# FP4 weights decoded four codes to a word instead of one, with the casts on ScalarE and the order around the MLP rearranged

## The diff under test

ScalarE casts the 384 int32 codes of a step to bytes (`pack`). VectorE's three operations then run on words that hold four codes: a shift by 4 into the other half of `code` for the low nibbles, and a shift-and-mask and a join over both halves (192 words in all, where it was 384). GpSimd reads the two halves of `code` as FP8 side by side, no longer every fourth byte. Step 4 is decoded during QKV too; VectorE's subtraction of step 2 and GpSimd's product of step 3 come earlier in their engines' order, GpSimd's subtraction of step 3 later, behind the second front's normalization. Idle products (`keep_clock`): two more after the last keys, five instead of four after the transposes.

```diff
-        code0, at = place("code0", [P, 3, P], I32, at)
-        code1, at = place("code1", [P, 3, P], I32, at)
+        code0, at = place("code0", [P, 2, 3 * P // 4], U32, at)
+        code1, at = place("code1", [P, 2, 3 * P // 4], U32, at)
-        field, at = place("field", [P, 3, P], I32, at)
+        field, at = place("field", [P, 2, 3 * P // 4], U32, at)
...
@@ TensorE @@
+            pe.wait_ge(S["k_done"], NG * KC)
+            keep_clock(2)
             pe.wait_ge(S["f_lo"], 4)
             for U in range(2 * NG):
                 attention_turn(U)
-            keep_clock(4)
+            keep_clock(5)
...
@@ ScalarE @@
+            def pack(step):
+                act.wait_ge(pk_loaded[step % RING], step // RING * 16 + 16)
+                if step >= 2:
+                    act.wait_ge(S["dq_w"], step - 1)
+                act.activation(code[step % 2][:, 1, :].bitcast(U8), pk[step % RING][:].rearrange("p m c -> p (m c)"),
+                               ACT.Copy).then_inc(S["dq_pack"], 1)
...
             keys(0, 0)
+            pack(0)
             queries(0, 0)
+            pack(1)
             keys(0, 1)
             front(2)
             front(3)
             queries(0, 1)
             dequant_hi(0)
+            pack(2)
+            dequant_hi(1)
+            pack(3)
             keys(1, 0)
-            dequant_hi(1)
             queries(1, 0)
+            pack(EARLY)
+            dequant_hi(2)
             keys(1, 1)
             queries(1, 1)
-            dequant_hi(2)
...
             front(FB + 1)
+            pack(AHEAD)
...
                 if EARLY <= n + AHEAD - 1 < FC:
                     dequant_hi(n + AHEAD - 1)
+                if n + AHEAD + 1 < FC:
+                    pack(n + AHEAD + 1)
...
@@ VectorE @@
             def codes_spread(step):
-                pks, cd = pk[step % RING], code[step % 2]
-                dve.wait_ge(pk_loaded[step % RING], step // RING * 16 + 16)
-                if step >= 2:
-                    dve.wait_ge(S["dq_w"], step - 1)
-                dve.scalar_tensor_tensor(cd[:], pks[:], 12, pks[:], ALU.logical_shift_left, ALU.bitwise_or) \
-                    .then_inc(S["dq_f"], 1)
+                cd = code[step % 2]
+                dve.wait_ge(S["dq_pack"], step + 1)
+                dve.tensor_scalar(cd[:, 0, :], cd[:, 1, :], 4, None, ALU.logical_shift_left).then_inc(S["dq_f"], 1)
...
-                dve.tensor_scalar(field[:], cd[:], 2, 0x1C1C, ALU.logical_shift_right, ALU.bitwise_and) \
+                dve.tensor_scalar(field[:], cd[:], 2, 0x1C1C1C1C, ALU.logical_shift_right, ALU.bitwise_and) \
...
-                dve.scalar_tensor_tensor(cd[:], cd[:], 0x8080, field[:], ALU.bitwise_and, ALU.bitwise_or) \
+                dve.scalar_tensor_tensor(cd[:], cd[:], 0x80808080, field[:], ALU.bitwise_and, ALU.bitwise_or) \
...
             codes(0)
+            codes(1)
             front_lo(2)
             front_lo(3)
-            codes(1)
             v_sum(0, 0)
             v_sum(0, 1)
             codes(2)
+            dequant_lo(1)
             codes(3)
-            dequant_lo(1)
+            codes(EARLY)
+            dequant_lo(2)
...
             front_norm(FB + 1)
-            dequant_lo(2)
-            codes(EARLY)
             front_lo(FB + 1)
...
@@ GpSimd @@
-                low = cd[:].bitcast(FP8).rearrange("p m (c e) -> p m e c", e=4)
                 for nib in range(2):
-                    last = pool.tensor_tensor(w[:, :, nib, :], low[:, :, 1 - nib, :], sc[s][:], ALU.mult)
+                    values = cd[:, nib, :].bitcast(FP8).rearrange("p (m c) -> p m c", m=3)
+                    last = pool.tensor_tensor(w[:, :, nib, :], values, sc[s][:], ALU.mult)
...
             dequant(2)
+            dequant(3)
             pool.wait_ge(S["col_tot"], 1)
             pool.tensor_tensor(colrn[:], coltot[:, 0:4], neghalf[:], ALU.pow).then_inc(S["col_rn"], 1)
-            dequant(3)
             updates(UA)
             front(FB)
+            front(FB + 1)
+            pool.wait_ge(S["f_xn"], FB + 2)
             dequant_lo(EARLY - 1)
-            front(FB + 1)
             dequant(EARLY)
```

More of the change, by code:

```diff
@@ L21 @@
 U32 = mybir.dt.uint32
+U8 = mybir.dt.uint8
 FP8 = mybir.dt.float8e4
@@ L234, in build_program @@
                  "u_turned u_stats u_mv u_var u_rstd u_shift u_off u_added x_shifted end_mean end_centred end_added "
-                 "proj k_copied k_done v_done q_done dq_f dq_code dq_w dq_hi dq_lo dq_lo_v col_tot col_rn col_rnkq col_c scaled scaled_act "
+                 "proj k_copied k_done v_done q_done dq_pack dq_f dq_code dq_w dq_hi dq_lo dq_lo_v col_tot col_rn col_rnkq col_c scaled scaled_act "
                  "pre_ready up_ready act_done hid_ready hid_hi hid_lo down_done acc_copied "
```

## What the kernel has to compute

```python
x = x + ln(attn0(ln(x)))   # qkv = x@W+b; q, k normalized over the sequence; q * sum(k*v)
x = x + ln(ffn0(ln(x)))    # Wd @ (gelu(Wg x) * (Wu x)), MLP_DIM 2048
x = x + ln(attn1(ln(x)))   # 16 heads, linear attention
x = x + ln(ffn1(ln(x)))    # 8 experts, top 2

# Wg, Wu, Wd of ffn0 come as codes: an int32 holds two 4-bit codes (values 0 to 31)
low, high = W_packed & 15, W_packed >> 4 & 15
W = LUT[stack(low, high)] * scales   # LUT: 0 .5 1 1.5 2 3 4 6 and the same with a minus sign
```

## The kernel as it stood

| | before |
|---|---|
| time, median of 3 runs | 288.92 us (288.67 to 288.97) |
| profiled execution: its time / span of the slowest core | 288.35 us / 286.3 us |
| PE busy | 259.8 us (91%) |
| DVE busy | 194.1 us (68%) |
| ACT busy | 116.2 us (41%) |
| POOL busy | 103.7 us (36%) |
| DVE's share of the chain that ended last | 22% |

### Its profile

The page is one execution under the profiler, slowest core; times in us unless marked ns, Lnnn a source line. Parts: engine busy times, 40 slices in busy tenths (PEclk is TensorE's granted clock), DMA queues, the critical chain, the costliest instruction groups (busy, mean ns, idle before and its releaser), DMA issues.

```text
span 286.3 us, 4005 instructions; the slowest of 8 cores (285.6 to 286.3 us)
## 1 busy us (share of the span) xinstructions
PE 259.8 (91%) x1433; PEld 215.7 (75%) x1433; DVE 194.1 (68%) x401; ACT 116.2 (41%) x198; POOL 103.7 (36%) x131
## 2 busy tenths in 40 slices
PE   6699396999999999999999999999998779999991
PEld 4588275977877887888888988898887448768891
DVE  3859979899999985625895424379645884553545
ACT  2377631333443433514414336553435601633412
POOL 2236663767878784002390004404101144100002
PEclk9689868999999999999999999999999999999997
DMA  6932110111322001300000075000000000000002
GB/s 146 260 120 86 55 56 0 56 55 57 110 78 90 0 2 60 124 2 0 0 2 1 0 219 201 0 2 1 0 2 0 0 1 2 0 0 2 0 0 73
DMA packets 8466, 13.35 MB, mean 47 GB/s; under 512 B 1376, under 2 KB 7536, under 8 KB 8192
## 3 DMA queue, kind: packets, MB, share of 16 engines
q1 hardware_dynamic: 8448, 13.11, 14.7%
HBM read 12.58 MB, written 0.52 MB: 46 GB/s over the span
## 4 chain that ended last, share of the span: by engine, by line
PE 57%; DVE 22%; issue 8%; POOL 7%; ACT 3%; DMA 2%; SPq 1%; DVEq 0%; POOLq 0%
PE ps L330 18%; PE ps L332 16%; PE ps L331 16%; POOL weight L1333 5%; DVE code L910 4%; DVE field L915 4%; PE ps L346 2%; DVE hl L1025 2%; DMA bq<-bqkv 2%; PE ps L571 1%; DVE code L922 1%; DVE xl L867 1%; DVE hid L1019 1%; DVE xn L859 1%; ACT xh L645 1%
## 5 line engine op out<-in xcount | busy, mean ns | idle before, releaser
L330 PE MATMUL ps<-xl,wfh 128*128 128x512 f32 (+1 forms) x136 | 54.1, 397 | 3.9 <-DVE hid L1019 2.4
L332 PE MATMUL ps<-xh,wfl 128*128 128x512 f32 (+1 forms) x136 | 52.6, 386 | 0.0
L331 PE MATMUL ps<-xh,wfh 128*128 128x512 f32 (+1 forms) x136 | 52.3, 385 | 0.0
L1333 POOL TENSOR_TENSOR weight<-code,sc 128x384 f32<-128x384 fp8e4 x32 | 39.4, 1250 | 17.4 <-DVE code L922 17.4
L718 ACT ACTIVATE hh<-hid 128x512 fp32r<-128x512 f32 x32 | 20.2, 632 | 49.5 <-DVE hid L1019 49.5
L1025 DVE TENSOR_TENSOR hl<-hid,hh 128x512 fp32r<-128x512 f32 x32 | 30.3, 947 | 14.7 <-ACT hh L718 14.7
L330 PE MATMUL ps<-wfl,hh 128*128 128x256 f32 x128 | 36.5, 285 | 0.8 <-issue 0.7
L331 PE MATMUL ps<-wfh,hh 128*128 128x256 f32 x128 | 36.2, 283 | 0.0
L332 PE MATMUL ps<-wfh,hl 128*128 128x256 f32 x128 | 36.1, 282 | 0.0
L1019 DVE TENSOR_TENSOR hid<-hid,ps 128x512 f32<-128x512 f32 x32 | 21.7, 677 | 18.9 <-PE ps L332 13.5
L330 PEld LDWEIGHTS ps<-xl,wfh 128*128 128x128 f32 x136 | 26.3, 194 | 9.9 <-DVE hid L1019 4.1
(11 more groups left out here) (183 smaller groups left out, 569.6 us busy)
## 6 DMA issues: line engine op xcount, KB each, us to landing
pk<-packed SPq DMA_DIRECT2D x16, 192.0 KB, 2.6
sc<-scales SPq DMA_DIRECT2D x16, 192.0 KB
w1raw<-w SPq DMA_DIRECT2D x1, 1408.0 KB, 8.4
w2raw<-w SPq DMA_DIRECT2D x1, 1408.0 KB, 12.2
x<-x_in SPq DMA_DIRECT2D x4, 256.0 KB, 5.4
wcraw<-wl SPq DMA_DIRECT2D x1, 1024.0 KB, 6.5
waraw<-wqkv SPq DMA_DIRECT2D x3, 256.0 KB, 6.0
out<-x SPq DMA_DIRECT2D x2, 256.0 KB, 2.4
```

What stands on the lines that cost most here:

```text
L330: pe.matmul(dst, ah, bl, start=start and k == 0, stop=False, skip_group_check=not group_check)
L331: pe.matmul(dst, ah, bh, start=False, stop=False, skip_group_check=not group_check)
L332: last = pe.matmul(dst, al, bh, start=False, stop=stop and k == n - 1, skip_group_check=not group_check)
L1333: last = pool.tensor_tensor(w[:, :, nib, :], low[:, :, 1 - nib, :], sc[s][:], ALU.mult)
```

## Measured

Run time went down by 3.3%.

The changed kernel takes 279.13 us (median of 4 runs, 278.94 to 279.86) against 288.85 us before: 0.9669 times, 95% interval 0.965 to 0.9687, so 9.7 us less. The profiled execution took 279.86 us; the slowest core's span is 277.7 us (core 3), the median core's 276.0 us. Executions in a slower state, in which one die ran longer than the other at a lower granted clock, are left out of all times and ratios here: three of the six with the order as before, and one each with the old decode, with the old idle products and with two operations more in either place.

The account below looks back on a forecast made before the run. VectorE's chain was taken to bound the kernel up to the MLP, VectorE and GpSimd its decoding steps. Gains of 4.5 us in the MLP and 4.0 us ahead, 8.5 us off 288.9, gave 280.4 us (276.5 to 285).

Parts of the forecast that it names:

- 4.5 us in the MLP: MLP decoding steps: gain counted from shorter VectorE words and faster GpSimd products, out of at most 6.2 us.
- 4.0 us ahead of it: Before the MLP: 1 us from short norm operations, 1.5 us from the normalization, 1.5 us from fronts and clock.
- The step that held: MLP up to 110.1 us: VectorE (48.4 of 51.6 us busy) and GpSimd (40.8) set the pace, not TensorE.
- a possible 6.2 us: MLP: what would go if all eleven decoding steps ran at 4.13 us instead of 4.69 us.
- as GpSimd stays fairly full: MLP decoding steps: the reason for counting 4.5 us of gain instead of 6.2 us.
- VectorE's words a quarter as long: MLP decoding: words a quarter as long were to leave little of VectorE's share in the chain of waits.
- GpSimd's pair of products of 1.94 us: MLP decoding: GpSimd's products should come nearer to the 1.94 us a pair takes where VectorE is quiet.
- right that they stay: Ahead of the MLP: despite casts (0.5 us each) and a conversion before ScalarE's last queries, column totals come when they did.
- The forecast's way to a slower kernel: ScalarE: casts wait for GpSimd's weights, delaying the last key and query copies and each gelu; 290 us, slower chance 0.04.
- The short column operations: After the column totals: GpSimd no longer works on step 3 beside VectorE's short norm operations, 1 us gained.
- The normalization gave 1.5 us: First front: normalization beside GpSimd's subtraction should fall from 2.21 us to its later twin's 0.74 us, gaining 1.5 us.
- the emptier way between the two fronts and the clock: Before the MLP: no conversion or decode between the last two fronts, and TensorE's clock falling less, together 1.5 us.

Follow-up runs that it names:

- two operations more in either place: Changed kernel plus two unneeded VectorE operations in each decoding MLP step, right behind the join (285.03 us) or right ahead of it (284.65 us).

## Afterwards

### Why the prediction was right

The forecast was 280.4 us (276.5 to 285) as the sum of two gains, 4.5 us in the MLP and 4.0 us ahead of it; 279.13 us was measured.

Both gains came out larger, by 1.25 and 0.7 us, so the sum doesn't hold by errors that cancel.

**The MLP: right mechanism, size too small.** The step that held: the MLP's decoding steps ran at the pace of VectorE and GpSimd, not of TensorE, and words of four codes free VectorE. This is the main cause of the gain. The MLP went from 135.5 to 129.75 us, and with the old decode alone put back it took 135.5 us again (the whole kernel 288.9 us, since what the order then saved ahead of the MLP was lost to later column totals and behind the MLP). How the gain divides between the two engines is only in part shown. Before, the chain of waits in the decoding stretch ran 31% over VectorE's three operations and 25% over GpSimd's products. Added VectorE work alone is enough for most of it: two operations that nothing needs, 0.55 us each in every decoding step, about the 1.18 us that the decode had lost, made the MLP 134.2 us, while one made it 130.3 us. GpSimd's reading is worth less: bytes four apart instead of side by side, with all else kept, made it 130.9 us. The forecast counted 4.5 of a possible 6.2 us "as GpSimd stays fairly full"; that term was too small. GpSimd's product fell from 1346 to 1059 ns, it is busy 37.9 of 52.4 us, and TensorE has no gap left in the decoding stretch: 5.75 us came, all that there was to get. The 6.2 us took 4.13 us, the mean of the later steps, as TensorE's pace; with TensorE busy 129.24 of 129.7 us a step of the MLP takes 4.19 us.

Two readings of the forecast were off without harm. It had VectorE's words a quarter as long, which would leave little of its share; only the shift has a quarter (96 of 384), the other two operations have half, and 1.39 of 2.57 us a step stayed. And it took GpSimd's pair of products of 1.94 us as one beside a quiet VectorE; it stood beside VectorE's short norm operations, which waited for it. In the changed kernel's MLP the pair takes 2.12 us on average.

Part of VectorE's relief is fewer collisions. With GpSimd quiet the three operations took 0.55 + 0.36 + 0.56 = 1.47 us before and 0.20 + 0.26 + 0.36 = 0.82 us after; in the MLP they took 2.57 and 1.39 us. So of the 1.18 us about 0.65 are less work and 0.53 less time lost beside GpSimd (part of it came back in VectorE's subtraction, 948 to 1440 ns). The same shift-and-mask on 192 words takes 0.26 us when GpSimd is quiet and 0.85 us beside its product; the join takes 0.35 us, and 0.80 us on average where two added operations stand ahead of it. The normalization that stood beside a GpSimd subtraction of 1.80 us took 2.21 us, 0.74 us alone; a shift of 0.20 us that began 0.77 us into a subtraction of 1.85 us took 1.15 us and ended 0.07 us after it. The Trainium skill, "SBUF — State Buffer", "Who interferes with whom", says that VectorE and GpSimd share one pair of ports: a VectorE instruction that needs it (in a two-port mode, or with two inputs in SBUF against a GpSimd instruction that reads there) and a GpSimd instruction exclude each other, the first holding the pair for its whole instruction while the other is blocked. These rows are near that; in which mode an instruction ran, none of them shows.

**The column totals: right that they stay, nearly.** Casts and a conversion stand before ScalarE's last queries, the casts at 0.52 us each where 0.5 us had been estimated without a measured one, and the totals came 0.4 us later in the median, less than the cores differ (29.7 to 31.9 us). The forecast's way to a slower kernel was that the casts wait on ScalarE for GpSimd's weights. Ahead of the MLP one cast does, that of step 4, for 0.87 us on the profiled core. In the MLP's decoding stretch ScalarE's conversions wait for GpSimd for 8.0 us in all on core 0 (17.7 us before), the longest 1.7 us, but TensorE has no gap there, so it costs nothing; ScalarE is busy 28.3 of 52.4 us.

**From the totals to the MLP: 4.0 us forecast, 4.7 us measured.** The short column operations no longer collide (0.80 and 0.85 us became 0.16 us each): on core 0 the scaling begins 2.02 instead of 3.20 us after the totals, 1.2 us, where 1 us was forecast. The normalization gave 1.5 us, as forecast. The rest, forecast at 1.5 us for the emptier way between the two fronts and the clock, gave 2.0 us. With the old order put back this leg grew by 2.9 us, with the old idle products by 0.2 to 0.3 us on six cores and 1.1 to 1.2 us on two, and with the old decode by 0.7 us. So the order carries most of it; about 0.8 of the 4.7 us is in none of the three. Before, the clock was 0.50 at the first MLP products on core 0. With the new order it is 1.00 there on every core even without the extra idle products, and with the old order it is about 0.50 on three of eight cores even with them: there the order, not the idle products, kept the clock.

**What was given back.** The leg behind the MLP, whose instructions are the same, took 97.7 to 98.5 us on single cores before and 97.6 to 99.8 us after (97.6 to 101.3 us in a second profile of the changed kernel). The slowest core sets the time, so some of the 10 us saved up to the end of the MLP (5.75 + 4.7 - 0.4) can go there; the forecast had no term for it.

### What to carry to other kernels

Where two engines share a round of decoding, price their operations as they run beside each other, not alone: here VectorE's went from 2.57 to 1.39 us a step and GpSimd's product from 1.35 to 1.06 us with it, of which about half is its reading side by side. What a stage loses to its helpers is read from its steps against those where TensorE sets the pace (4.69 against 4.13 us before, 4.19 in the changed kernel), and all of it can come back once each helper has room under that pace: here VectorE was busy 43.95 of 50.1 us, 0.54 us more per step then cost 0.55 us in all, and 1.1 us more cost 4.45 us. Bulk work that nobody waits for yet belongs where the engine beside it isn't on the chain: moving it was worth 2.9 us without removing anything.

### What the runs showed that was not expected

The clock behind the MLP. TensorE's granted clock fell in the expert stage on some cores of the changed kernel, with TensorE busy without a gap in the profile, and stayed at 1.00 on others that ran the same instructions. Ahead of the fall shown here, from 243.3 to 247.5 us, two of every five of TensorE's products had 16 rows instead of 128; on core 2 the same products ran without a fall. Core 3 (busy by engine, PEclk):

```profile
246.00:247.00 1.00, 1.00 (x8) 0.73 (x6) 0.00 (x0) 0.00 (x0) 0.00 (x0) 1.00 0.00 0
247.00:248.00 1.00, 1.00 (x4) 0.63 (x4) 0.24 (x1) 0.00 (x0) 0.00 (x0) 0.81 0.00 0
248.00:249.00 1.00, 1.00 (x3) 0.72 (x3) 0.44 (x1) 0.00 (x0) 0.00 (x0) 0.50 0.00 0
249.00:250.00 1.00, 1.00 (x4) 0.80 (x3) 0.00 (x0) 0.00 (x0) 0.00 (x0) 0.50 0.00 0
250.00:251.00 1.00, 1.00 (x6) 0.90 (x5) 0.00 (x0) 0.47 (x1) 0.00 (x0) 0.50 0.00 0
251.00:252.00 1.00, 1.00 (x10) 1.00 (x9) 0.23 (x1) 0.73 (x2) 0.00 (x0) 0.98 0.06 16
```

and core 2 over the same work:

```profile
241.60:249.60 8.00, 8.00 (x43) 5.97 (x41) 2.49 (x4) 2.41 (x4) 0.00 (x0) 1.00 0.01 2
```

The level of 0.50 is 1.2 GHz, as the Trainium skill, "TensorE: Matmul & The Clock Gate", "Part 1: The HAM clock gate (the "warmup" mystery)", gives for its lower state. Why some cores meet it there and others don't was not tried. In the second profile of the changed kernel the leg took 97.6 us on core 6, with TensorE busy 86.2 us, and 101.3 us on core 0, with TensorE busy 89.1 us, so much of that difference of 3.7 us goes with the clock.

GpSimd's reading of FP8 bytes: the shortest pairs of products took 1.99 us with bytes four apart and 1.72 us with bytes side by side, about 0.13 us per operation.

A short VectorE operation can lose several times its own length to a collision: the shift on 96 words took 0.20 us in quiet, 0.88 us beside a GpSimd product and 1.15 us beside a GpSimd subtraction.
